# Swin window attention in a fused image and text kernel: bias added from PSUM into SBUF, maximum and subtraction taken there, transposed values as 64x64 tiles

## What was changed

VectorE adds the bias while it reads the scores from PSUM and writes the sum into `e` in SBUF. The maximum reads `e`, and the subtraction works in place in `e`. So the scores' banks are free after the addition, and the next product of scores there waits for `biased` and not for `centred`. The subtraction now stands behind the division and behind the copy of values, where these occur in a quarter.

The values of a row are made in one go in its first quarter, after the addition of that quarter, as 16 products of 64x64 (one for each window and image) and not eight of 128x128, into the first pair of score banks. ScalarE copies one image's values (in the first quarter) and VectorE the other's (in the second quarter, between maximum and subtraction), and the scores of the third quarter wait for both. The bank `gp` is no longer used by the values, so the keys' product waits for an earlier reader. GpSimd stages the row after the next one quarter later.

```diff
--- before.py
+++ after.py
@@ -390,6 +390,13 @@
         op = core.ps(ctx, f"at{blk}_op", [P, 512])
         gp = core.ps(ctx, f"at{blk}_gp", [P, 512])
 
+        def value_slots(j, half, odd):
+            to = slice(16 + odd * HD, 16 + odd * HD + HD)
+            return vb[:, j, :, :].rearrange("p w (h d) -> p w h d", d=32)[:, :, 4 * half:4 * half + 4, to]
+
+        def value_rows(half, odd):
+            return scores[0:2 * WN, 0, half, :].rearrange("p (w h d) -> p w h d", w=NW, d=2 * HD)[:, :, :, odd * HD:odd * HD + HD]
+
         def schedule(emit_prep, emit_slot, finish, eng, unrolled=False):
 
             emit_prep(0)
@@ -440,7 +447,7 @@
             @block.gpsimd
             def _(pool):
                 def stage(k, j, c):
-                    pool.wait_ge(vt_mm, CREDIT + 2 * (BC + c + 1 - 2))
+                    pool.wait_ge(vt_mm, CREDIT + BC + c + 1 - 2)
                     for part in window_parts(shifted, j, k):
                         for twin in range(2):
                             last = pool.tensor_copy(window_view(xw[:, j, :], part, twin), image_view(xn, j, part))
@@ -498,10 +505,10 @@
                         mask_heads(1 - j, c + 1, q - 1)
                     if q == 3 and not is_first(c):
                         residual(k - (1 - j), (j + 1) % 2, c - 1)
-                    if q == 1 and not (isinstance(k, int) and k == NW - 1):
-                        stage(k + 1, j, c + 2)
                     if q == 2:
                         text_steps(k, 4 * j + 2)
+                    if q == 2 and not (isinstance(k, int) and k == NW - 1):
+                        stage(k + 1, j, c + 2)
 
                 def finish():
                     residual(NW - 1, 1, NCH - 1)
@@ -524,32 +531,33 @@
 
                 def k_product(j, c):
                     pe.wait_ge(staged, CREDIT + BC + c + 1)
-                    pe.wait_ge(vt_out, CREDIT + 2 * (BC + c))
+                    if c in (1, 2):
+                        pe.wait_ge(q_out, CREDIT + BC + c)
+                    elif c > 2:
+                        pe.wait_ge(proj_out, CREDIT + BC + c - 2)
                     pe.matmul(gp[:, :ROW], p["wk"], one_of_twins(j), start=True, stop=True).then_inc(k_mm, 1)
 
                 def q_product(j, c):
                     pe.wait_ge(k_out, CREDIT + BC + c + 1)
                     pe.matmul(gp[:, :ROW], p["wq"], one_of_twins(j), start=True, stop=True).then_inc(q_mm, 1)
 
-                def v_products(j, c, half_row, before):
-                    if half_row:
-                        pe.wait_ge(vt_out, CREDIT + 2 * (BC + c) + 1)
-                    elif before is not None:
-                        pe.wait_ge(proj_out, CREDIT + BC + before + 1)
-                    else:
-                        pe.wait_ge(q_out, CREDIT + BC + c + 1)
-                    for w in range(4):
-                        win = 4 * half_row + w
-                        m = pe.matmul(gp[0:2 * WN, w * P:(w + 1) * P],
-                                      xw[:, j, win * 2 * WN:(win + 1) * 2 * WN], p["wv"],
-                                      start=True, stop=True)
+                def v_products(j, c):
+                    pe.wait_ge(biased, CREDIT + BQ + 4 * c + 1)
+                    for win in range(NW):
+                        for half in range(2):
+                            rows = slice(64 * half, 64 * half + 64)
+                            m = pe.matmul(scores[0:2 * WN, 0, half, win * C:win * C + C],
+                                          xw[rows, j, win * 2 * WN:(win + 1) * 2 * WN], p["wv"][rows, rows],
+                                          start=True, stop=True)
                     m.then_inc(vt_mm, 1)
 
                 def score(j, c, q):
                     g = c * 4 + q
                     pe.wait_ge(q_out, CREDIT + BC + c + 1)
                     pe.wait_ge(k_masked, CREDIT + BQ + g + 1)
-                    pe.wait_ge(centred, CREDIT + BQ + g + 1 - 2)
+                    pe.wait_ge(biased, CREDIT + BQ + g + 1 - 2)
+                    if q == 2:
+                        pe.wait_ge(vt_out, CREDIT + 2 * (BC + c + 1))
                     for w in range(2):
                         first = (2 * q + w) * WN
                         for half in range(2):
@@ -616,7 +624,7 @@
                     if q_row is not None:
                         pe.wait_ge(q_out, CREDIT + BC + q_row + 1)
                     else:
-                        pe.wait_ge(vt_out, CREDIT + 2 * (BC + NCH))
+                        pe.wait_ge(proj_out, CREDIT + BC + NCH - 2)
                     for half in range(2):
                         m = pe.matmul(gp[64 - 64 * half:128 - 64 * half, :ROW], p["wo"][:, half, :], oc[:, :],
                                       start=True, stop=True)
@@ -654,8 +662,6 @@
                     pe.wait_ge(zeroed, CREDIT + 2 * (blk + 1))
                     k_product(0, 0)
                     q_product(0, 0)
-                    v_products(0, 0, 0, None)
-                    v_products(0, 0, 1, None)
                     score(0, 0, 0)
 
                 def slot(k, j, c, q):
@@ -665,8 +671,6 @@
                     ahead = not is_last(c)
                     if behind:
                         transposes(cb, qb)
-                    if q == 0 and not is_first(c):
-                        v_products(j, c, 1, None)
                     if q == 2 and ahead:
                         text_read(k, 4 * j + 2)
                         q_product(1 - j, c + 1)
@@ -677,12 +681,12 @@
                         score(j, c, q + 1)
                     elif ahead:
                         score(1 - j, c + 1, 0)
+                    if q == 0:
+                        v_products(j, c)
                     if q == 1:
                         text_steps(k, 4 * j + 1, c)
                     if behind:
                         values(jb, cb, qb)
-                    if q == 3 and ahead:
-                        v_products(1 - j, c + 1, 0, None if is_first(c) else c - 1)
                     if q == 0 and ahead:
                         k_product(1 - j, c + 1)
                     if q == 2:
@@ -712,17 +716,13 @@
                     act.activation(qf[:, j, 0:ROW], gp[:, :ROW], ACT.Identity, scale=HD ** -0.5,
                                    bias=p["bq_scaled"][:, :]).then_inc(q_out, 1)
 
-                def vt_copy(j, c, half_row):
-
-                    act.wait_ge(vt_mm, CREDIT + 2 * (BC + c) + half_row + 1)
+                def vt_copy(j, c):
+
+                    act.wait_ge(vt_mm, CREDIT + BC + c + 1)
                     act.wait_ge(pv_mm, CREDIT + 8 * (BC + c - 1))
                     for odd in range(2):
-                        d = slice(odd * HD, odd * HD + HD)
-                        to = slice(16 + odd * HD, 16 + odd * HD + HD)
-                        m = act.activation(vb[:, j, 4 * half_row:4 * half_row + 4, :]
-                                           .rearrange("p w (h d) -> p w h d", d=32)[:, :, :, to],
-                                           gp[0:2 * WN, :].rearrange("p (w h d) -> p w h d", w=4, d=2 * HD)[:, :, :, d],
-                                           ACT.Copy, scale=core.paritymask[:, odd * HD:odd * HD + 1])
+                        m = act.activation(value_slots(j, 1, odd), value_rows(1, odd), ACT.Copy,
+                                           scale=core.paritymask[:, odd * HD:odd * HD + 1])
                     m.then_inc(vt_out, 1)
 
                 def exponential(c, q):
@@ -811,8 +811,6 @@
                     act.wait_ge(zeroed, CREDIT + 2 * (blk + 1))
                     k_copy(0, 0)
                     q_copies(0, 0)
-                    vt_copy(0, 0, 0)
-                    vt_copy(0, 0, 1)
 
                 def quarter_before(c, q):
                     return (c - 1, 3) if q == 0 else (c, q - 1)
@@ -828,8 +826,6 @@
                     if behind:
                         pt_copy(cb, qb, 0)
                         pt_copy(cb, qb, 1)
-                    if q == 0 and not is_first(c):
-                        vt_copy(j, c, 1)
                     if q == 2 and ahead:
                         q_copies(1 - j, c + 1)
                     if q == 3 and not is_first(c):
@@ -837,14 +833,14 @@
                     text_steps(k, 4 * j + q)
                     if not (is_first(c) and q == 0):
                         exponential(*quarter_before(c, q))
+                    if q == 0:
+                        vt_copy(j, c)
                     if q == 0 and ahead:
                         k_copy(1 - j, c + 1)
                     if q == 0:
                         text_affine(k, 4 * j)
                     if q == 1:
                         text_from_bank(k, 4 * j + 1)
-                    if q == 3 and ahead:
-                        vt_copy(1 - j, c + 1, 0)
                     text_gates(k, 4 * j + q)
 
                 def finish():
@@ -866,21 +862,29 @@
                     sc = scores[:, q % 2, :, :NH * WN]
```

(33 more changed lines are left out.)

## What the kernel has to compute

```python
def _swin_block(x, p, shift, rpi, amask):      # windows of 7x7 = 49 tokens, 8 heads of 8 channels
    h = _layernorm(x, p['n1g'], p['n1b'])
    ...
    q, k, v = (qkv[0], qkv[1], qkv[2])
    attn = jnp.einsum('bhnd,bhmd->bhnm', q * SCALE, k)
    attn = attn + p['rpb'][rpi].transpose(2, 0, 1)[None]
    ...                                          # second block: plus a mask of -100 or 0
    attn = jax.nn.softmax(attn, axis=-1)
    o = jnp.einsum('bhnm,bhmd->bhnd', attn, v)
    o = o @ p['proj_w'].T + p['proj_b']
```

## Baseline

| | before |
|---|---|
| time, median of 3 runs | 1996.84 us (1996.11 to 1998.34) |
| the profiled execution | 1996.44 us, span 1994.5 us |
| mean granted clock of TensorE, share of full | 0.855 |
| busy: TensorE, VectorE, ScalarE, GpSimd | 81%, 68%, 68%, 65% |
| attention of block one, first to last quarter | about 86 to 333 us of the span |
| attention of block two | about 456 to 707 us of the span |

### Profiler output for the unedited kernel

The page is one execution under the profiler, slowest core; times in us unless marked ns, Lnnn a source line. Parts: engine busy times, 40 slices in busy tenths (PEclk is TensorE's granted clock), DMA queues, the critical chain, the costliest instruction groups (busy, mean ns, idle before and its releaser), DMA issues. The chain is left out here.

```text
span 1994.5 us, 43394 instructions
## 1 busy us (share of the span) xinstructions
PE 1620.8 (81%) x15064; PEld 646.9 (32%) x15064; DVE 1355.7 (68%) x1937; ACT 1348.5 (68%) x2690; POOL 1293.0 (65%) x1462
## 2 busy tenths in 40 slices
PE   6699997887999969867776777677776586599999
PEld 2255554224555522312221222222221122233332
DVE  4488885335888841498999999999999624422221
ACT  6588886665888866767766677677765377455555
POOL 4756662336676640389999999999999622255554
PEclk9899998998999989967677667777665699799999
DMA  2000000000000000256655566556655000255553
GB/s 77 4 6 5 8 5 3 1 1 5 8 6 8 3 2 1 53 130 134 143 120 117 134 136 133 116 124 133 137 126 115 22 0 1 48 114 124 112 117 82
DMA packets 61896, 130.36 MB, mean 65 GB/s; under 512 B 19264, under 2 KB 38528, under 8 KB 59392
## 3 DMA queue, kind: packets, MB, share of 16 engines
q1 hardware_dynamic: 61696, 127.73, 28.6%
HBM read 110.27 MB, written 17.44 MB: 64 GB/s over the span
## 5 line engine op out<-in xcount | busy, mean ns | idle before, releaser
L1449 POOL TENSOR_TENSOR mb_hc<-mb_hst,mb_crep 128x396 f32<-128x396 f32 x512 | 516.0, 1026 | 40.6 <-DVE mb_hst L1405 36.8
L1405 DVE TENSOR_TENSOR_SCAN mb_hst<-mb_da,mb_carry,mb_dr 128x396 f32<-128x396 f32 x448 | 465.3, 1039 | 0.0
L1269 ACT ACTIVATE mb_da<-mb_rep,a_t 128x396 f32<-128x396 f32 x512 | 304.6, 619 | 153.6 <-DVE mb_hst L1405 146.4
L1391 DVE TENSOR_TENSOR mb_dr<-mb_rep,mb_brep 128x396 f32<-128x396 f32 x512 | 287.6, 562 | 6.0 <-issue 5.9
L1219 PE MATMUL mb_ysum<-mb_hc,pack_mamba 128*32 128x396 f32 x1024 | 161.0, 713 | 109.8 <-POOL mb_hc L1449 109.3
L1649 ACT ACTIVATE me_hid<-me_ps,pack_moe 128x396 f32<-128x396 f32 x256 | 137.1, 587 | 124.9 <-PE me_ps L1586 124.9
L462 POOL TENSOR_TENSOR at_km<-at_kf,pack_base 128x784 f32<-128x784 f32 x128 | 192.3, 1513 | 44.1 <-ACT at_kf L707 42.8
L1637 POOL TENSOR_TENSOR me_xm<-y,me_spread 128x396 f32<-128x396 f32 x128 | 130.5, 1026 | 130.6 <-PE me_ps L1586 80.1
L1207 PE MATMUL mb_brep<-mb_bc,pack_mamba 32*128 32x396 f32 x256 | 157.2, 703 | 30.9 <-DVE mb_dr L1391 30.4
L869 DVE TENSOR_TENSOR at_scores<-at_scores,bias 128x784 f32<-128x784 f32 x128 | 125.5, 981 | 78.4 <-PE at_scores L557 75.9
L737 ACT ACTIVATE at_pt<-at_tp 98x512 f32<-98x512 f32 x256 | 137.4, 588 | 30.0 <-PE at_tp L569 29.9
(11 more groups left out here) (215 smaller groups left out, 3096.0 us busy)
## 6 DMA issues: line engine op xcount, KB each, us to landing
mb_rep<-dt_rows SPq DMA_DIRECT2D x128, 396.0 KB, 6.8
mb_crep<-c_rows SPq DMA_DIRECT2D x128, 198.0 KB, 8.4
me_spread<-c_rows SPq DMA_DIRECT2D x32, 792.0 KB, 8.1
dt_rows<-mb_dtu SPq DMA_DIRECT2D x32, 396.0 KB, 2.4
out_dram<-me_tok SPq DMA_DIRECT2D x32, 99.0 KB
tx_w<-txt_w_dram SPq DMA_DIRECT2D x12, 129.0 KB, 2.1
pack_swin<-swin_dram SPq DMA_DIRECT2D x2, 649.5 KB, 6.0
pack_mamba<-mamba_dram SPq DMA_DIRECT2D x1, 1040.5 KB, 8.6
```

The costliest lines, as they stand in the source:

```text
L1269: act.activation(da[:, g % DAB, :], rep[:, k % 2, w % 4, 0, :], ACT.Exp, scale=p["A"][:, w:w + 1]).then_inc(decay, 1)
L1391: dve.tensor_tensor(dr[g % DRB][:, :CH], rep[:, k % 2, w % 4, 1, :], brep[g4 % 2][:, :CH], ALU.mult).then_inc(driven, 1)
L1405: dve.tensor_tensor_scan(hst[:, g % HSB, :], da[:, g % DAB, :], dr[g % DRB][:, :CH], before, ALU.mult, ALU.add).then_inc(scanned, 1)
L1449: pool.tensor_tensor(hc[:, g % HCB, :], hst[:, g % HSB, :], crep[:, k % 2, w // 4, :], ALU.mult).then_inc(hc_done, 1)
```

## A guess before measuring

TensorE, the fullest engine in the two attentions, was to share the bound with VectorE. 27 us from 32 rows plus 7 us from both block starts made 34 us less, 1963 us, range 1947 to 1984 us.

## Timing with the edit

The edit saved 0.84% of the run time.

| | before | after |
|---|---|---|
| time, median | 1997.59 us (1996.11 to 2000.41, 4 runs) | 1982.24 us (1977.66 to 1982.67, 4 runs) |
| ratio, 95% interval | | 0.9916 [0.9898, 0.9935] |
| the profiled execution, its span | 1996.44 us, 1994.5 us | 1982.05 us, 1980.3 us |
| busy VectorE, ScalarE, GpSimd in the whole span | 1355.7, 1348.5, 1293.0 us | 1396.6, 1326.4, 1337.9 us |

What follows compares the result with a forecast made beforehand.

Steps and rivals of the forecast that it cites:

- the 34 expected: Whole kernel: 34 us less, from 27 us over 32 attention rows and 7 us for both block starts.
- What bounds the attention: Both attentions: TensorE fullest at 14.5 us a row, falling to about 13.5; VectorE rising from 12.6 to 13.4, sharing the bound.
- The start of each block: Start of each attention block: value products no longer ahead of scores, up to 4.9 us a block, 7 us counted for both.
- The rows: Attention rows: 14.5 us each instead of 15.4, given as 0.85 us less, 27 us over 32 rows.
- VectorE's 13.4 us: VectorE's load per attention row: 12.6 us plus some 0.84 us of value copies, nothing back for reading SBUF.
- reading SBUF looked free: VectorE in attention: no change for reading SBUF, 571 ns with both inputs there against 568 ns with one in PSUM.
- The risk: Attention's 128 subtractions, two SBUF inputs beside busy GpSimd: at 0.5 us more each, about 2012 us; slower overall 0.09.
- The value products on TensorE: Attention rows: two products of 1.12 us and 0.43 us idle go; 32 small-tile passes of about 1.3 us come.
- The value copies on VectorE: Attention rows: half of ScalarE's value copies, some 0.84 us a row, move to VectorE.
- The early release of the score banks: Attention rows: score banks released after the addition, not the subtraction; removes most of VectorE's waits for scores, 0.95 us at a row's boundary.

Runs made afterwards that it cites:

- the softmax part: Kernel before, values untouched: bias added from PSUM into SBUF, maximum and subtraction there, scores released after the addition, division between maximum and subtraction; 2011.8 us, ratio 1.0063.

## Afterwards

### Why the forecast gain came out at less than half

**Main cause.** Once the subtraction of the softmax reads two tensors from SBUF, VectorE and GpSimd block each other, and VectorE, loaded with half of the value copies too, then sets the row together with TensorE. The change took 1982.2 us against 1997.6 before; with the subtraction replaced by an instruction of the same 784 columns and the same 0.96 us, but one SBUF input, it took 1963.3 us. So the blocking cost about 19 us of the 34 expected (14 us between the two traced executions). Most of what VectorE got back by it was the subtraction's, 27 us of busy time; another 7 us came from the text model's scan, which fell from 1300 to 718 ns. That 1963 us was also the forecast is in part luck: there the rows gave 22 us where 27 were counted, and the blocks' starts 10 us where 7 were counted.

**What bounds the attention: right in kind, TensorE's share too low.** TensorE was named as the fullest engine, with 14.5 us of a row, and VectorE as the next one, which would rise and share the bound. After the change VectorE was busy for 93% of block one's attention (221 of 238 us) and TensorE for 94%. But TensorE was expected to fall to 13.5 us a row and came to 14.0 us (224 us for 16 rows). A row was counted as 15.4 us by dividing the whole stretch by 16; without the block's start and end it is 15.0 us.

**The start of each block: right, a little small.** It was argued that the scores begin up to 4.9 us earlier, because the values' products no longer stand ahead of them, and 7 us were counted for both blocks. From the zeroing of the values' tile to the first subtraction it was 17.9 and 18.4 us before, 13.0 and 13.5 us after: 9.8 us for both. The kernel with the values part alone (the small products in the score banks and the shared copies, with the softmax of before), which gained 9.7 us, gained nearly all of it there (its rows took 15.03 and 14.93 us).

**The rows: this step failed.** 0.85 us a row, 27 us in all, were expected (15.4 less 14.5 is nearer to 0.9, or 30 us over 32 rows). The rows went from 15.02 to 14.68 us and from 15.05 to 14.95 us, which is 5.4 and 1.5 us over 63 quarters each, 6.9 us in all. The term that was mis-sized is VectorE's 13.4 us. It was put together from an addition that takes 571 ns with both inputs in SBUF and a product that takes 568 ns with one in PSUM, so that reading SBUF looked free. But that addition lies in the MLP, between 1615 and 1666 us, where GpSimd has no instruction; the row gave the price of the instruction alone. In the attention GpSimd was at work for more than half of the time already before the change (141 of 247 us), and there the same kind of instruction, the subtraction, had a mean of 1176 and a maximum of 2351 ns, against 975 ns in the kernel before. VectorE's busy time came to 13.8 us for each of the 16 rows in 238 us; with one SBUF input in the subtraction's place it was 12.9 us. GpSimd's own masks rose from 1513 to 1667 ns.

**The risk was named, and left out of the sum.** "The subtraction reads both inputs from SBUF beside a busy GpSimd" was given as the strongest way to slower, at 0.5 us on each. The mechanism was the right one; it cost 0.2 us in the mean, and should have stood in the sum with a size of its own and not only among the risks.

The Trainium skill, "SBUF — State Buffer", section "Who interferes with whom", states that a VectorE instruction with two SBUF inputs contends with a GpSimd instruction that reads SBUF, that the one issued second waits for the whole of the other, and that a reduction never contends on this chip. The trace agrees for most: 62 of the 65 subtractions that began inside a GpSimd instruction other than the text model's clamp ended 0.83 to 0.86 us after it, and the reduction in the subtraction's place took 952 to 971 ns at all 128 places. It does not agree for the 12 that began inside that clamp: they ended 0.16 to 0.19 us ahead of its end, so they did not wait for the whole of it. The same section says that an instruction in a two-port mode contends too. That fits the subtraction of a constant, which took 621 ns in the median and up to 1950 ns.

**The value products on TensorE: priced a little low.** 1.3 us was estimated from transposes of 64 rows; they took 1.53 us from start to next start, and their busy time was 1.69 us a row, 0.2 to 0.4 us more. Still they replace two products of 1.12 us and an idle time of 0.43 us.

**The value copies on VectorE: right in size (0.86 us a row), wrong in what they cost.** They were treated as a load that VectorE could share. With both copies on ScalarE the kernel took 1963.4 us, again 19 us less, while the subtraction still took 1160 ns. With the copy merely moved ahead of the maximum, TensorE's waits for it fell from 20.4 to 6.7 us and the time stayed at 1981.0 us. So it is VectorE's load that counts, and 0.2 us of blocking per quarter and 0.86 us of copies per row are two loads of nearly the same size on the same engine: 25.7 us and 27.5 us over the whole kernel. Taking either away brings the time to 1963 us. Taking both away was not tried, but more relief of VectorE did not help. When the subtraction was replaced by a shorter one of a constant, its mean fell by 457 ns, 58 us over the kernel and so more than both loads together, and VectorE was busy for 12.0 us a row; the kernel still took 1964.0 us, with rows of 14.37 us. In block two, VectorE's 12.3, 13.0 and 13.4 us a row in the three kernels went with rows of 14.37, 14.39 and 14.37 us, and TensorE was busy for 13.7 to 13.9 us in each. So up to 13.4 us VectorE does not set the row; that TensorE's work and its waits do is what these numbers suggest, but no run changed TensorE's load alone.

**The early release of the score banks: right only together with the rest.** It was said to remove most of VectorE's waits for scores. In the whole change these fell from 76 to 40 us. Of them 35 us before and 25 us after lie ahead of the two blocks' first additions, so that inside the rows they fell from 41 to 15 us. By itself, with the addition written to SBUF, the softmax part made the kernel slower: 2011.8 against 1997.3 us, with the subtraction at 1354 ns. By itself the values part left the rows nearly as they were, as TensorE waited for the first quarter's subtraction. Added up, the parts would be 4.8 us slower (14.5 less 9.7); together they gain 15.4 us, so that some 20 us come from their working together.

### What to carry to other kernels

A row that prices an instruction holds only for what the other engines do beside it. When a change gives a VectorE instruction its second SBUF input, look whether GpSimd works in that stretch, and count the blocking on both engines in the sum, not among the risks. Where two engines stand at 93% and 94%, the load of the second counts too: here moving 0.86 us a row of copies from VectorE to ScalarE, which was busy for 77%, gave 19 us. It counts only up to a point: a kernel in which VectorE was relieved of twice as much, by a shorter subtraction, was no faster.

### What the runs showed of the hardware

The blocking of the subtractions by the masks is all or nothing: with GpSimd still a subtraction took 0.96 to 0.98 us, and one that began inside a GpSimd instruction ended 0.83 to 0.86 us after it, so about 0.14 us of its start is hidden. The other way round a mask ended 1.37 to 1.38 us after the subtraction in which it had begun. A subtraction need not wait for all of a GpSimd instruction, though. The twelve exceptions all began inside the text model's clamp, here in the timelines of GpSimd and of VectorE:

```profile
165.85 1.50 POOL L497 TENSOR_SCALAR tx_ex<-tx_ex 128x384 f32<-128x384 f32 x1
```

```profile
166.09 1.09 DVE L878 TENSOR_TENSOR at_e<-at_e,at_mx 128x784 f32<-128x784 f32 x1
```

The subtraction starts 0.24 us into it and ends 0.17 us ahead of its end, only 0.12 us longer than usual. In the kernel with all value copies on ScalarE the twelve subtractions beside the clamp began later, 0.49 to 0.50 us into it, and took 0.97 us: no wait at all. The clamp itself does wait. In the kernel with the softmax part alone it began inside a subtraction 11 times, and ended 1.35 to 1.38 us after it, 2.10 to 2.22 us in all. If a subtraction ends 0.83 us after it is let go, as beside the masks, the clamp holds it for about the first 0.5 of its 1.50 us (an estimate: 0.24 + 1.09 - 0.83). Why this instruction, 1.50 us for 384 columns, blocks so little was not tried.
